# The gated network of the temporal layer computed inside the decay loop, and the experts' weights turned in the combine loop

## What was changed

The separate block `gated_ffn` is gone. Its gated network runs inside the decay loop, for the batch two behind: turn b computes it for batch b-2. Each batch needs, on TensorE, four transposes (`turn_x`), sixteen products of 153 columns (`gate_up`) and eight of 192 columns (`down`); on ScalarE a square, a scaling, a copy and a tanh; on VectorE a reduction, a scalar step, two gating steps and an addition; on GpSimd a power and the addition of h2. x2 is no longer stored; the sum x3 is moved on chip into `h3` by three transfers for each batch. After the last turn the gated network of the last two batches is still to be done. The weights of the eight experts are turned in the combine loop, one expert in each two turns, with single staging buffers and loads issued by ScalarE; the shared expert's are turned ahead of the decay loop. The blank rows are written at the start of the decay block. `h3`, `wguT` and `wdT` now live through both loops.

```diff
-def combine(nc, t, psum, th):
+def combine(nc, t, psum, th, wguT, wdT):
...
+            def load_weights(e):
+                for n, of in enumerate((t["ffn_Wg"], t["ffn_Wu"])):
+                    act.dma_start(stage_gu[:, n, :, :], of[e, :, :].rearrange("(j p) d -> p j d", p=128)).then_inc(s["gu_in"], 16)
+                act.dma_start(stage_d[:, :, :], t["ffn_Wd"][e, :, :].rearrange("(c p) f -> p c f", p=DC)).then_inc(s["d_in"], 16)
+            def copy_gu(e, n):
+                act.wait_ge(s["wt_ps"], 3 * e + n + 2)
+                nc.scalar.copy(wguT[:, bass.ds(e, 1), n, :, :].rearrange("p x c f -> p (x c) f"), psum[0:DC, 6:8, 0:F1]).then_inc(s["wt_out"], 1)
+            def copy_d(e):
+                act.wait_ge(s["wt_ps"], 3 * e + 1)
+                nc.scalar.copy(wdT[:, bass.ds(e, 1), 0:2, :].rearrange("p x j d -> p (x j) d"), psum[:, 6, 0:2 * D].rearrange("p (j d) -> p j d", j=2))
+                nc.scalar.copy(wdT[:, bass.ds(e, 1), 2, :].rearrange("p x d -> p (x d)"), psum[:, 7, 0:D]).then_inc(s["wt_out"], 1)
+            load_weights(0)
...
             def turn(b, u, k):
                 act.wait_ge(s["xrT_ps"], b + 1)
                 act.wait_ge(s["lat_ps"], b)
                 nc.scalar.copy(xrT[:, :, :], psum[0:DC, 2:4, 0:N]).then_inc(s["xrT_ready"], 1)
+                if u:
+                    copy_gu(k, 0)
+                else:
+                    copy_d(k)
                 act.wait_ge(s["lat_ps"], b + 1)
                 act.wait_ge(s["lat_ready"], b)
                 nc.scalar.activation(lth[:, :], psum[:, 4, 0:N], ACT.Tanh, scale=0.5).then_inc(s["lth_ready"], 1)
+                if u:
+                    copy_gu(k, 1)
+                    if not (isinstance(b, int) and b == B - 1):
+                        load_weights(k + 1)
                 act.wait_ge(s["reso_ps"], b + 1)
...
+            def turn_gu(e, n):
+                pe.wait_ge(s["gu_in"], 32 * e + 32)
+                pe.wait_ge(s["wt_out"], 3 * e + n + 1)
+                for c in range(2):
+                    for j in range(FJ):
+                        mm = nc.tensor.transpose(psum[0:DC, 6 + c, 128 * j:128 * j + 128],
+                                                 stage_gu[:, n, j, c * DC:c * DC + DC], ident[:, :])
+                mm.then_inc(s["wt_ps"], 1)
+            def turn_d(e):
+                pe.wait_ge(s["d_in"], 16 * e + 16)
+                pe.wait_ge(s["wt_out"], 3 * e)
+                for j in range(FJ):
+                    for c in range(2):
+                        at = (j % 2) * D + c * DC
+                        mm = nc.tensor.transpose(psum[:, 6 + j // 2, at:at + DC], stage_d[:, c, 128 * j:128 * j + 128], ident[0:DC, 0:DC])
+                mm.then_inc(s["wt_ps"], 1)
             def turn(b, u, k):
                 following = not (isinstance(b, int) and b == 0)
@@ -1245,15 +1300,23 @@
                     pe.wait_ge(s["consts_in"], 64)
                 if following:
                     turned(b - 1)
+                    if u:
+                        turn_d(k)
+                    else:
+                        turn_gu(k - 1, 0)
                 product(b, u, k, 1, (0, NG // 2))
                 if following:
                     latent(b - 1)
                 product(b, u, k, 1, (NG // 2, NG))
                 if following:
+                    if not u:
+                        turn_gu(k - 1, 1)
                     resonance(b - 1)
             run(pe, turn)
             turned(B - 1)
+            turn_gu(E1 - 1, 0)
             latent(B - 1)
+            turn_gu(E1 - 1, 1)
             resonance(B - 1)
...
-def decay_attention(nc, t, psum, th, vgate, decay):
+def decay_attention(nc, t, psum, th, vgate, decay, h3, wguT, wdT):
...
             turn(0, 0, 0, 0)
-            with eng.Fori(0, B // 2 - 1) as pair:
-                turn(pair * 2 + 1, 1, pair, pair)
-                turn(pair * 2 + 2, 0, pair + 1, pair)
+            turn(1, 1, 0, 0)
+            turn(2, 0, 1, 0)
+            turn(3, 1, 1, 1)
+            with eng.Fori(0, B // 2 - 3) as pair:
+                turn(pair * 2 + 4, 0, pair + 2, pair + 1)
...
+            def load_h(b, u):
+                for tile in range(2):
+                    sp.dma_start(h2[:, u, tile, :], t["h2_dram"][b, TILE_AT[tile]:TILE_AT[tile] + 128, :]).then_inc(h_in[u], 16)
+            def keep(f, u, m):
+                sp.wait_ge(s["x3_ready"], f + 1)
+                if u == 0:
+                    parts = ((1, 0, NPATCH, 0, 0), (0, 0, 77, 0, NPATCH), (0, 77, 128, 1, 0))
+                else:
+                    parts = ((1, 0, NPATCH, 1, 51), (0, 0, 26, 1, 76), (0, 26, 128, 2, 0))
+                for tile, r0, r1, k, p0 in parts:
+                    sp.dma_start(h3[p0:p0 + r1 - r0, bass.ds(3 * m + k, 1), :].rearrange("p x d -> p (x d)"),
+                                 x3[r0:r1, u, tile, :]).then_inc(x3_stored[u], 16)
...
-                    store(b)
-                    load_y(b + 2, u)
-            store(B - 2)
-            store(B - 1)
-            sp.wait_ge(s["x2_stored"], 32 * B)
+                load_h(u, u)
+            for dst, of in ((w1[:, :, :], t["attn_w1"].rearrange("(c p) k -> p c k", p=DC)),
+                            (w2[:, :, :], t["attn_w2"].rearrange("(c p) k -> p c k", p=DC)),
+                            (w3[:, :, :], t["attn_w3"].rearrange("(j p) k -> p j k", p=128))):
+                sp.dma_start(dst, of).then_inc(s["w_in"], 16)
+            sp.dma_start(nwt[:, :], t["attn_ffn_ln_w"].rearrange("(c p) -> p c", p=DC), allow_slow_non_contiguous=True).then_inc(s["w_in"], 16)
+            sp.wait_ge(s["blank_ready"], 3)
+            sp.dma_start(sorted_rows(t).rearrange("(t p) w -> p t w", p=128),
+                         blank[:, :].unsqueeze(1).to_broadcast([128, RT, ROWW])).then_inc(s["blanked"], 16)
+            def step(b, u):
+                sp.wait_ge(s["wl_ps"], 2 * b + 2)
+                load_lat(b + 2, u)
+                sp.wait_ge(s["x2_ready"], b + 1)
+                load_y(b + 2, u)
+            step(0, 0)
+            step(1, 1)
+            keep(0, 0, 0)
+            load_h(2, 0)
+            step(2, 0)
+            keep(1, 1, 0)
...
+            def scale_x(f):
+                pool.wait_ge(s["ssx_ready"], f + 1)
+                pool.wait_ge(s["xr_ready"], f)
+                nc.gpsimd.tensor_tensor(rx[:, :], ssx[:, :], half[:, :], ALU.pow).then_inc(s["rx_ready"], 1)
+            def add_h(f, u, m):
+                pool.wait_ge(s["x2_ready"], f + 1)
+                pool.wait_ge(h_in[u], 32 * m + 32)
+                if not early(f):
+                    pool.wait_ge(s["x3_ready"], f - 1)
+                nc.gpsimd.tensor_tensor(xh[:, u, :, :], x2[:, u, :, :], h2[:, u, :, :], ALU.add).then_inc(s["xh_ready"], 1)
             def turn(b, u, k, before):
+                if not early(b):
+                    scale_x(b - 2)
                 front(b)
+                if not early(b):
+                    add_h(b - 2, u, k - 1)
+                if first(b):
+                    for w in (w1, w2):
+                        if w is w1:
+                            pool.wait_ge(s["w_in"], 4 * 16)
+                        nc.gpsimd.tensor_tensor(w[:, :, :], w[:, :, :], nwt[:, :].unsqueeze(2).to_broadcast([DC, 2, HID]),
+                                                ALU.mult).then_inc(s["w_ready"], 1)
                 if not first(b):
                     back(b - 1)
             run(pool, turn)
+            scale_x(B - 2)
+            add_h(B - 2, 0, B // 2 - 1)
             back(B - 1)
+            scale_x(B - 1)
+            add_h(B - 1, 1, B // 2 - 1)
...
+            def square_sum(f):
+                dve.wait_ge(s["sqx_ready"], f + 1)
+                dve.wait_ge(s["rx_ready"], f)
+                ch.link(nc.vector.tensor_reduce(ssx[:, :], xsq[:, :, :], AXX, ALU.add))
+                nc.vector.tensor_scalar(ssx[:, :], ssx[:, :], 1.0 / D, RMS_EPS, ALU.mult, ALU.add).then_inc(s["ssx_ready"], 1)
+            def gated(f):
+                dve.wait_ge(s["gth_ready"], f + 1)
+                nc.vector.scalar_tensor_tensor(gth[:, :, :], gth[:, :, :], 1.0, psum[:, 4:8, 0:N], ALU.add, ALU.mult).then_inc(s["g2_ready"], 1)
+                dve.wait_ge(s["g2_ready"], f + 1)
+                dve.wait_ge(s["dn_ps"], f)
+                nc.vector.scalar_tensor_tensor(hid[:, :, :], gth[:, :, :], 0.5, psum[:, 4:8, N:2 * N], ALU.mult, ALU.mult).then_inc(s["hid_ready"], 1)
+            def add_x(f, u, m):
+                dve.wait_ge(s["dn_ps"], f + 1)
+                dve.wait_ge(s["xh_ready"], f + 1)
+                dve.wait_ge(x3_stored[u], 48 * m)
+                nc.vector.tensor_tensor(x3[:, u, :, :], psum[:, 4, 0:2 * D].rearrange("p (t d) -> p t d", t=2), xh[:, u, :, :],
+                                        ALU.add).then_inc(s["x3_ready"], 1)
...
             def turn(b, u, k, before):
                 if first(b):
                     ch.base, ch.n = 0, 0
+                elif early(b):
```

(195 more changed lines are left out.)

205 lines of the change are left out of this document (24 added, 181 removed).

## The program it belongs to

```python
def _L1_attn_ref(x, ln_w, w_comp, ..., ffn_ln_w, w1, w2, w3):
    ...
    latent = jax.nn.silu(x_norm @ w_comp)          # combine loop
    ...                                            # decay loop: attention with decay, gate and normalisation
    out = rmsnorm(out, memn_w)
    attn_out = out @ w_proj * jax.nn.silu(latent @ w_outgate)
    x = x + attn_out                               # "x2" in the kernel
    xn = rmsnorm(x, ffn_ln_w)
    ffn_out = jax.nn.silu(xn @ w1) * (xn @ w2) @ w3    # the gated network, 192 -> 512 -> 192
    return x + ffn_out

def _L1_ffn_ref(x, w_router, expert_bias, Wg, Wu, Wd, sg, su, sd):
    def _swiglu(xf, wg, wu, wd):
        return jax.nn.silu(xf @ wg.T) * (xf @ wu.T) @ wd.T
    ...
    routed, _ = jax.lax.scan(body, jnp.zeros_like(xf), (Wg, Wu, Wd, comb.T))   # 8 experts, F = 384
    return routed + _swiglu(xf, sg, su, sd)

h = h + _L1_attn_ref(_layernorm(h), ...)
h = h + _L1_ffn_ref(_layernorm(h), ...)
```

## The kernel as it stood

| | us |
|---|---|
| time before, median of 3 runs | 2363.63 |
| lowest and highest run | 2362.41, 2378.55 |
| the profiled execution, its own time | 2361.55 |
| its span in the profile | 2359.9 |
| TensorE matmul busy in the span | 1923.7 (82%) |
| VectorE busy | 936.5 (40%) |
| ScalarE busy | 611.7 (26%) |
| GpSimd busy | 350.6 (15%) |

### One profiled run, no edit

How to read it: one execution, slowest core, us unless ns; L and a number is a source line. 1 busy time by engine, 2 the same in 40 slices (tenths; PEclk the granted TensorE clock), 3 DMA queues, 4 the chain that set the end, 5 groups by cost and what they waited for, 6 DMA issues and landing times. The chain is left out here.

```text
span 2359.9 us, 27091 instructions
## 1 busy us (share of the span) xinstructions
PE 1923.7 (82%) x8466; PEld 1433.1 (61%) x8466; DVE 936.5 (40%) x1920; ACT 611.7 (26%) x995; POOL 350.6 (15%) x496
## 2 busy tenths in 40 slices
PE   3995699999599999997885688888826977699991
PEld 2553355554499999996774466666615655466660
DVE  3653655554122222221334665665512335122222
ACT  1000133332344444441001333433303101012220
POOL 0110011111011111111010111111100001622220
PEclk9876788887699999998887666666657996799995
DMA  4222011111344344443663000000046000111112
GB/s 111 58 66 70 4 44 44 42 44 38 91 127 127 128 128 131 129 130 106 185 194 92 18 14 13 20 13 13 15 128 173 0 3 6 52 30 42 43 39 96
DMA packets 196201, 165.54 MB, mean 70 GB/s; under 512 B 27571, under 2 KB 183487, under 8 KB 196116
## 3 DMA queue, kind: packets, MB, share of 16 engines
q1 hardware_dynamic: 175652, 136.68, 20.5%
q0 software_dynamic: 11424, 20.23, 2.6%
q10 hardware_dynamic: 9072, 7.96, 1.2%
HBM read 115.24 MB, written 51.88 MB: 71 GB/s over the span
## 5 line engine op out<-in xcount | busy, mean ns | idle before, releaser
L1032 PE MATMUL banks<-exp_w,exp_hT 128*128 128x192 f32 x1536 | 254.6, 326 | 0.0
L1032 PEld LDWEIGHTS banks<-exp_w,exp_hT 128*128 128x128 f32 x1536 | 251.2, 190 | 2.4
L1020 PE MATMUL banks<-exp_sls,exp_w1s 128*128 128x512 f32 x960 | 232.4, 400 | 13.9 <-DVE exp_sls L983 13.9
L1020 PEld LDWEIGHTS banks<-exp_sls,exp_w1s 128*128 128x128 f32 x960 | 183.0, 192 | 51.2 <-issue 14.6
L969 ACT ACTIVATE exp_hT<-banks,exp_b1T 128x512 f32<-128x512 f32 x192 | 132.1, 688 | 261.2 <-PE banks L1020 261.2
L830 PE MATMUL banks<-dsp_phins,dsp_xnTs 96*128 96x512 f32 x384 | 135.2, 529 | 21.7 <-DVE dsp_phins L707 16.1
L979 DVE TENSOR_TENSOR exp_w1s<-exp_w,exp_w1s 128x768 fp32r<-128x768 f32 x32 | 30.6, 958 | 304.6 <-ACT exp_w1s L959 304.6
L2453 PE MATMUL banks<-ff_wguT,moe_xsT 96*128 x368 | 130.8, 499 | 14.3 <-ACT moe_xsT L2349 14.0
L843 PE MATMUL banks<-dsp_dw,dsp_xn 128*128 128x512 f32 (+3 forms) x256 | 138.3, 653 | 1.6 <-ACT dsp_cwT L793 1.6
L945 POOL DMA_DIRECT2D eo_dram<-exp_eo x128 | 70.7, 553 | 447.3 <-DVE exp_eo L993 436.6
L830 PEld LDWEIGHTS banks<-dsp_phins,dsp_xnTs 96*128 96x128 f32 x384 | 102.2, 271 | 49.7 <-DVE dsp_phins L707 17.0
(11 more groups left out here) (357 smaller groups left out, 3090.0 us busy)
## 6 DMA issues: line engine op xcount, KB each, us to landing
exp_w<-in_L_ffn_w_dram SPq DMA_DIRECT2D x32, 576.0 KB, 4.4
exp_w<-in_L_ffn_w_dram SPq DMA_DIRECT2D x32, 384.0 KB, 6.0
exp_w<-in_L_ffn_w_dram SPq DMA_DIRECT2D x64, 192.0 KB, 6.7
eo_dram<-exp_eo POOLq DMA_DIRECT2D x128, 96.0 KB, 5.8
cmb_eo<-eo_dram SPq DMA_DIRECT2D x16, 768.0 KB, 6.1
cwT_dram<-dsp_cwT SPq DMA_DIRECT2D x16, 612.0 KB, 4.9
cmb_cw<-cwT_dram SPq DMA_DIRECT2D x16, 612.0 KB, 4.4
cwT_dram<-ffn_blank SPq DMA_DIRECT2D x1, 4508.0 KB, 35.8
```

The source lines that it names most:

```text
L1020: mm = nc.tensor.matmul(psum[:, j, :], w1s[:, wp, 128 * j:128 * j + 128], sls[:, xp, c, :], start=(n == 0), stop=(n == len(parts) - 1))
L1032: mm = nc.tensor.matmul(psum[:, 6 + n, a * D:a * D + D], hT[:, u, j, at:at + 128], w2[:, u, j, :], start=(j == 0), stop=(j == HJ - 1))
```

## On the chip

Run time went down by 0.67%.

The changed kernel takes 2349.22 us (median of 17 runs, 2340.13 to 2365.09), the kernel before 2364.03 us in the same comparison (17 runs). The ratio is 0.9933, 95% interval 0.9914 to 0.9951: about 15 us faster, less than 1%.

A forecast was written before the change was run, and what follows sets the result against it. The prediction took TensorE, which already fills both loops, to set the price in the decay loop. Its terms, 2363.6 - 212 + 98 + 35 + 20, gave about 2305 us, stated as 2300, range 2255 to 2345.

The forecast's parts named there:

- The block, 212 us: Separate gated stage between two barriers, 1729.0 to 1940.9 us: removing it takes about 212 us off the end.
- The combine loop, +20 us: Combine loop: turning one expert's weights and loading 0.44 MB more per turn make it grow by about 20 us.
- The decay loop, 7 us for each turn, 98 us: Decay loop: added gated products cost an estimated 7 us net per turn, 98 us over 14 turns.
- the slow price: Decay loop: TensorE's 3.6 ns per column before the clock rises, making a turn's added 3984 columns cost 14.5 us.
- The rival, that the clock stays low and each turn pays 14.5 us: Decay loop: 203 us in all, kernel near 2410 us; slower by over 1% was given chance 0.04.
- The tail, +35 us: After the decay loop's last turn: two more gated networks, the last one serial, cost about 35 us.
- The sum: Whole kernel: 2363.6 - 212 + 98 + 35 + 20 = about 2305 us, stated as 2300 us.

## Review

### Why the prediction was wrong

The forecast was 2300 us, 2255 to 2345; the kernel took 2349 us. The direction was right, the gain was a quarter of what I had forecast.

**The main cause.** Of the 212 us of the block, about 194 us came back in other stages: 125 us in the decay loop, 21 in its tail, 36 in the combine loop, 9 between the two loops, 4 ahead of combine. TensorE had been busy 83% of the combine loop and 89% of the decay loop. With all but three of the 24 products of each batch left out, the kernel took 2240.4 us instead of 2349.2: 21 of the 24 products cost 109 us. In their own block all of them had occupied TensorE for 109.5 us; that the two are so near is in part chance, for the three that were kept still took 1.7 us for each batch. Loop and tail together grew by 146 us, where the products' part of the block had taken 122. So the gated network itself saved nothing by the move, and what the change gained came from the part of the block in which TensorE stood (57 of the first 90 us) or turned weights. Two thirds of that gain were lost again to one late load in the combine loop: with the load of the down weights issued 11 us earlier the kernel took 2318.3 us, 31 us less, which would have been inside the stated range.

**The block, 212 us.** Right: 211.9 us between its first instruction and the next stage's. It was the one term that could be read off, since the block stood between two barriers.

**The combine loop, +20 us: the step that failed.** I priced the added transposes and bytes and took them for growth. The loop grew by 36 us, and neither was the reason: what my sum lacked was the wait for a load. TensorE waited 4 us for the down weights of six of the eight experts, 24.3 us in all, and after each wait ran at 1.2 GHz for another 3 to 6 us. With that load earlier, and the same bytes and transposes, the loop took 154.4 us, against 154.6 before and 151.3 with no turning at all: the right price of the work was 0 to 3 us. The turning fills TensorE's gaps; its mean granted clock in a window of the loop goes from 0.90 to 0.97, and the old products get 13.8 us shorter while the turning takes 18.8 us. What I should have done is to compare, for each load, the time of its issue and of its landing with the time of its first use. The changed kernel issues an expert's three loads together, the down weights last, when the up weights before them are copied. TensorE wants the down weights 4 us later, while they land after 7.6 us: 1.4 MB for the next batch is issued within 1.2 us of them and the DMA engines are full, at 348 GB/s. Only the gate and up loads had to wait until the up weights were turned; the staging buffer of the down weights is free a turn earlier, so the single buffer was enough.

The Trainium skill, DMA: Bandwidth & Descriptors, section Rules for kernel authors, says to issue a DMA early, compute, and wait for its semaphore late; the runs agree, with 31 us. The Trainium skill, TensorE: Matmul & The Clock Gate, section HAM oscillation — how this bites in real kernels, says that waits for DMA between groups of matmuls throw the clock back; the trace agrees, with 4.0 us of wait and 0.50 in the window after it, where 0.95 was granted in the window ahead.

**The decay loop, 7 us for each turn, 98 us: mechanism right, size a little small.** I said that the slow price would be paid only at the beginning of the added products, with the clock up behind them, and that the output product and the projection get cheaper. Gate and up start at 1.2 GHz, the clock rises almost 5 us later (I said 6), the output product fell from 4.19 to 2.11 us. But the turn grew by 8.6 us, 125 us over the loop. The 7 us were an estimate without terms of its own; I gave no price to the four transposes (1.2 us a turn), to the scores, which now run at the lower clock more often (0.3 us), and to half a microsecond in which `down` waits for its gated input. The rival, that the clock stays low and each turn pays 14.5 us, did not occur: the mean clock in a window of the loop went from 0.62 to 0.71.

**The tail, +35 us.** It was 21 us, from the last x2 to the next stage; part of what I had booked there lies inside the loop's 125. Loop and tail together were forecast at 133 us and measured at 146.

**Between the loops, nothing forecast, +9 us.** The shared expert's weights are turned there ahead of the first projection, which starts 39.9 us after the last batch of combine where it started 31.5 us after it. In the kernel with only the experts' weights moved this stretch is 79.6 us, near the 78.0 of before, so most of it belongs to what moved into the decay block. Which share the blank rows have in it was not tried.

**The sum.** It came to 2305 us. 13 us were missing in loop and tail, 19 in combine with its start, 9 between the loops: 41 of the 44 us up to the measured 2349.

**What each part brings.** The experts' weights in the combine loop, alone, made the kernel slower, 2386.8 against 2362.5 us: 43 us lost in that loop, 30 gained in the block. The step from there to the whole change, with the gated network in the decay loop, is the gain, 2387 to 2349 us: a block of 182 us against 143 us in loop and tail and 7 ahead of the loop make 32 of these 38 us; the rest lies in the stretches ahead, which move by as much from kernel to kernel. That fits the block's idle time, for of its first 61 us TensorE was busy 11.6.

### What to carry to other kernels

Work that moves from a block of its own into a loop whose bound engine is nearly full costs its own time there, at that loop's clock; the gain is mostly the idle time of the block, so read how much of the block its bound engine stood still. When loads move with the work, compare for each load the time at which it is issued and lands with its first use on the in-order engine, and issue it as early as its buffer allows: here waits of 4 us, one in two turns, ate 31 of some 45 us of gain. Extra work on an engine with gaps may be free if all its inputs are there, as the 18.8 us of turning were.

### What was not expected of the hardware

- A wait is dearer than its length. 24 us of waits recorded in the combine loop stood for 36 us of its time, and taking them away brought all 36 back: 22 us less idle time, and 14 us less for the same TensorE instructions. The windows around one wait show the second part: 0.95 granted ahead of it, 0.50 for 4.8 us behind it.
- Added work shortened the old work. With the weights' turning in its gaps, the largest group of TensorE's products in the combine loop took 92.9 us instead of 102.2, with the mean clock in a window of it at 0.97 instead of 0.90; the loop's length did not change.
- The same gated network cost TensorE 109.5 us in a block with mean clock 0.91 and 154.2 us in the decay loop and its tail, where the clock returns to 1.2 GHz in every turn, though TensorE is busy 31.0 of 34.2 us.
